# Token shift of the layer input: from column offsets at the split to a DMA in the token layout, by groups of four tiles

### Which function is being tuned?

```python
def shift_token(t):                      # second half of the features comes from the token before
    t1, t2 = jnp.split(t, 2, axis=-1)
    t2 = jnp.pad(t2, ((0, 0), (1, 0), (0, 0)))[:, :-1]
    return jnp.concatenate([t1, t2], axis=-1)

def _layer(x, wqkv, qs, ksc, wo, lg, lb, w1, b1, w2, b2):
    h = shift_token(x)
    q, k, v = heads of (h @ wqkv)        # 8 heads of 64
    q, k = rotary_xpos(l2norm(q) * qs, l2norm(k) * ksc)
    o = local_attention(q, k, v)         # window of 64, looks one window back
    x = x + o @ wo
    h = layernorm(shift_token(x)) * lg + lb
    a, g = jnp.split(h @ w1 + b1, 2, axis=-1)
    return x + (a * gelu(g)) @ w2 + b2

x = x + 0.5 * layers(layernorm(x))       # DEPTH = 2 layers, n = 1024, dim = 128
x = x + causal_attention(layernorm(x))
x = x + 0.5 * layers(layernorm(x))
```

### What does the change do?

Before the first tile of each group, the sync engine now moves four tiles of `y` into `shifted`, the second 64 features one token further; the last token of the first group of a layer goes through a small `carry` buffer to the second. TensorE transposes the four shifted tiles into one bank, ScalarE and VectorE each make hi and lo with one instruction of 128x512, and `hT_hi` and `hT_lo` hold exactly one group. The feed-forward shift uses the same helper. The product with `wo` goes into the bank that `oT` was in, which stays taken until `attend`; it is announced by a semaphore of its own. Costs and biases of the planner change, so the orders on all engines change.

```diff
-H_SLOTS, K_SLOTS = 3, 3
+K_SLOTS = 3
+SHIFTS = 5
...
+    def layer_input(self, s, f, age):
+        add = self.add
+        m = f * GROUP
+        source = [("i_norm", s, f) if layer_of(m) == 0 else ("ff_add", s, f - GROUPS)]
+        add("in_shift", s, f, "SP", 350, source, age)
+        add("xT", s, f, "PE", 440, [("in_shift", s, f)] + [(j, s, m - 1) if m else None for j in "qkv"], age, ["xT"])
+        add("hi", s, f, "ACT", 490, [("xT", s, f)], age)
+        add("lo", s, f, "DVE", 610, [("hi", s, f)], age)
...
-        add("xT", s, m, "PE", 115, [("i_norm", s, g) if layer_of(m) == 0 else ("ff_add", s, g - GROUPS),
-                                       lane("q", lane2), lane("k", lane2), lane("v", lane2)], age, ["xT"])
-        add("hi", s, m, "ACT", 370, [("xT", s, m)], age)
-        add("lo", s, m, "DVE", 480, [("hi", s, m)], age)
...
-        add("wo", s, m, "PE", 910, [("oT", s, m)], age, ["y"])
+        add("wo", s, m, "PE", 895, [("oT", s, m)], age)
...
-        over = ("ff_norm", s, f - 1) if f else None
-        add("ff_shift", s, f, "SP", 300, [("attend", s, m + i) for i in range(GROUP)] + [over], age)
+        add("ff_shift", s, f, "SP", 350, [("attend", s, m + i) for i in range(GROUP)], age)
...
-              "p0": "pT0", "p1": "pT1", "oT": "oT", "y": "attend", "ffT": "nT_lo", "gate0": "gelu0", "gate1": "gelu1",
+              "p0": "pT0", "p1": "pT1", "oT": "attend", "ffT": "nT_lo", "gate0": "gelu0", "gate1": "gelu1",
...
-        self.hT_hi = own("hT_hi", [P, H_SLOTS * P + 1], mybir.dt.float32r)
-        self.hT_lo = own("hT_lo", [P, H_SLOTS * P + 1], mybir.dt.float32r)
+        self.hT_hi = own("hT_hi", [P, GROUP * P], mybir.dt.float32r)
+        self.hT_lo = own("hT_lo", [P, GROUP * P], mybir.dt.float32r)
...
+            def shift_tokens(q, f, carried, signals):
+
+                g = f % GROUPS
+                a = g * GROUP
+                signal = signals[g]
+                up, src = q.shifted[:, a:a + GROUP, 64:128], q.y[:, a:a + GROUP, 64:128]
+                sp.dma_start(q.shifted[:, a:a + GROUP, 0:64], q.y[:, a:a + GROUP, 0:64]).then_inc(signal, 16)
+                sp.dma_start(up[16:128, :, :], src[15:127, :, :]).then_inc(signal, 16)
+                sp.dma_start(up[1:16, :, :], src[0:15, :, :]).then_inc(signal, 16)
+                sp.dma_start(up[0:1, 1:GROUP, :], src[127:128, 0:GROUP - 1, :]).then_inc(signal, 16)
+                if g == 0:
+                    if f:
+                        sp.wait_ge(signals[1], SHIFTS * 16 * (f // GROUPS))
+                    sp.dma_start(carried, src[127:128, GROUP - 1, :]).then_inc(signal, 16)
+                else:
+                    sp.wait_ge(signals[0], SHIFTS * 16 * (f // GROUPS + 1))
+                    sp.dma_start(up[0:1, 0, :], carried).then_inc(signal, 16)
...
+                if stage == "in_shift":
+                    if m * GROUP // TILES % LAYERS == 0:
+                        sp.wait_ge(input_norm.normed_ready, NO["input", s, m] + 1)
+                    else:
+                        sp.wait_ge(ff_added, NO["ff", s, m - GROUPS] + 1)
+                    shift_tokens(q, m, carry[s:s + 1, :], q.in_shifted)
...
-                    if lay == 0:
-                        pe.wait_ge(input_norm.normed_ready, NO["input", s, m // GROUP] + 1)
-                    else:
-                        pe.wait_ge(ff_added, NO["ff", s, m // GROUP - GROUPS] + 1)
+                    pe.wait_ge(q.in_shifted[m % GROUPS], SHIFTS * 16 * (m // GROUPS + 1))
                     b = take_bank(pe, "xT", s, m)
-                    filled(pe.transpose(b[:, 0:P], q.y[:, t, :], ident[:, :]), "xT", s, m)
+                    for i in range(GROUP):
+                        mm = pe.transpose(b[:, i * P:(i + 1) * P], q.shifted[:, m % GROUPS * GROUP + i, :], ident[:, :])
+                    filled(mm, "xT", s, m)
...
-                    b = take_bank(pe, "y", s, m)
+                    b = bank("oT", s, m)
...
-                    filled(mm, "y", s, m)
+                    mm.then_inc(wo_ready, 1)
...
+                    act.activation(q.hT_hi[:, :], b[:, :], ACT.Copy).then_inc(hi_ready, 1)
...
+                    dve.wait_ge(hi_ready, NO["in", s, m] + 1)
+                    dve.tensor_tensor(q.hT_lo[:, :], bank("xT", s, m)[:, :], q.hT_hi[:, :].bitcast(fp32),
+                                      ALU.subtract).then_inc(lo_ready, 1)
...
-                    b = wait_full(dve, "y", s, m)
+                    dve.wait_ge(wo_ready, k + 1)
+                    b = bank("oT", s, m)
                     dve.tensor_tensor(q.y[:, t, :], b[:, 0:D], q.y[:, t, :], ALU.add).then_inc(attended, 1)
```

More of the change, by code:

```diff
@@ L31 @@
 RING = 2
-H_SLOTS, K_SLOTS = 3, 3
+K_SLOTS = 3
 V_SLOTS, E_SLOTS = 4, 2
 W1_COLS = HID + N_CHUNKS * P
-SET_UP = 3 + 4 * LAYERS + 2 * LAYERS + 1
+SET_UP = 2 + 4 * LAYERS + 2 * LAYERS + 1
 LOADS = 6
-ZEROED = 2 + 5 * LANES
+SHIFTS = 5
+ZEROED = 2 + 3 * LANES
 def lane_tiles(s):
@@ L69 @@
 FF = [(s, m // GROUP) for s, m in LOCAL if m % GROUP == GROUP - 1]
+IN = [(s, m // GROUP) for s, m in LOCAL if m % GROUP == 0]
 INPUT = [(s, m // GROUP) for s, m in LOCAL if m % GROUP == 0 and m // TILES % LAYERS == 0]
@@ L72 @@
 NO = {}
-for kind, units in (("local", LOCAL), ("global", GLOBAL), ("ff", FF), ("input", INPUT), ("group", G_GROUPS)):
+for kind, units in (("local", LOCAL), ("global", GLOBAL), ("ff", FF), ("in", IN), ("input", INPUT), ("group", G_GROUPS)):
     NO.update({(kind, s, m): k for k, (s, m) in enumerate(units)})
@@ L133, in build @@
                     self.input_norm(s, m, age - 2)
+                if m % GROUP == 0:
+                    self.layer_input(s, m // GROUP, age)
                 self.local_tile(s, m, age)
@@ L153, in input_norm @@
         source += [("i_norm", *INPUT[n - 2]) if n >= 2 else None]
-        add("i_stats", s, g, "DVE", 1040, source, age)
+        add("i_stats", s, g, "DVE", 1300, source, age)
         add("i_rstd", s, g, "POOL", 1400, [("i_stats", s, g)], age)
         add("i_norm", s, g, "DVE", 1030, [("i_rstd", s, g)], age)
+    def layer_input(self, s, f, age):
[6 more added lines that the diff above has]
+        add("lo", s, f, "DVE", 610, [("hi", s, f)], age)
     def local_tile(self, s, m, age):
@@ L172, in local_tile @@
         ring_m = ring and (("mix", *ring[1:]) if ring[0] == "local" else ("g_mix", *ring[1:]))
-        add("xT", s, m, "PE", 115, [("i_norm", s, g) if layer_of(m) == 0 else ("ff_add", s, g - GROUPS),
-                                       lane("q", lane2), lane("k", lane2), lane("v", lane2)], age, ["xT"])
-        add("hi", s, m, "ACT", 370, [("xT", s, m)], age)
-        add("lo", s, m, "DVE", 480, [("hi", s, m)], age)
-        add("q", s, m, "PE", 705, [("lo", s, m), of("tk", two), of("tq", two), of("sums", two)], age, ["q"])
-        add("k", s, m, "PE", 705, [("lo", s, m), of("tk", two), of("tq", two), of("sums", two), ("q", s, m)], age, ["k"])
-        add("v", s, m, "PE", 705, [("lo", s, m), lane("mix", lane3)], age, ["v"])
+        add("q", s, m, "PE", 705, [("lo", s, g), of("tk", two), of("tq", two), of("sums", two)], age, ["q"])
+        add("k", s, m, "PE", 705, [("lo", s, g), of("tk", two), of("tq", two), of("sums", two), ("q", s, m)], age, ["k"])
+        add("v", s, m, "PE", 705, [("lo", s, g), lane("mix", lane3)], age, ["v"])
         add("sq_q", s, m, "ACT", 490, [("q", s, m)], age)
@@ L195, in local_tile @@
         add("kT", s, m, "ACT", 490 if m % K_SLOTS < K_SLOTS - 1 else 770, [("tk", s, m)], age)
-        add("scores", s, m, "PE", 1250, [("qT", s, m), ("kT", s, m), ring_p], age, ["s0", "s1"])
+        add("scores", s, m, "PE", 1260, [("qT", s, m), ("kT", s, m), ring_p], age, ["s0", "s1"])
         add("max0", s, m, "DVE", 640, [("scores", s, m), of("exp1", two)], age)
@@ L206, in local_tile @@
         add("pT1", s, m, "ACT", 490, [("tp1", s, m), ("pT0", s, m)], age)
-        add("mix", s, m, "PE", 1350, [("pT1", s, m), ("v_shift", s, m), of("wo", two)], age, ["oT"])
-        add("oT", s, m, OT_ENGINE, 600, [("mix", s, m)], age)
-        add("wo", s, m, "PE", 910, [("oT", s, m)], age, ["y"])
+        add("mix", s, m, "PE", 1130, [("pT1", s, m), ("v_shift", s, m), of("wo", two)], age, ["oT"])
+        add("oT", s, m, OT_ENGINE, 490, [("mix", s, m)], age)
+        add("wo", s, m, "PE", 895, [("oT", s, m)], age)
         add("attend", s, m, "DVE", 220, [("wo", s, m)], age)
@@ L218, in feed_forward @@
         m = f * GROUP
-        over = ("ff_norm", s, f - 1) if f else None
-        add("ff_shift", s, f, "SP", 300, [("attend", s, m + i) for i in range(GROUP)] + [over], age)
-        add("ff_stats", s, f, "DVE", 1040, [("ff_shift", s, f), ("ff_norm", *FF[n - 2]) if n >= 2 else None], age)
+        add("ff_shift", s, f, "SP", 350, [("attend", s, m + i) for i in range(GROUP)], age)
+        add("ff_stats", s, f, "DVE", 1300, [("ff_shift", s, f), ("ff_norm", *FF[n - 2]) if n >= 2 else None], age)
         add("ff_rstd", s, f, "POOL", 1400, [("ff_stats", s, f)], age)
@@ L234, in feed_forward @@
```

(70 more changed lines are left out.)

### What did one profiled run look like?

How to read it: one execution, slowest core, us unless ns; L and a number is a source line. 1 busy time by engine, 2 the same in 40 slices (tenths; PEclk the granted TensorE clock), 3 DMA queues, 4 the chain that set the end, 5 groups by cost and what they waited for, 6 DMA issues and landing times.

```text
span 1531.4 us, 41083 instructions
## 1 busy us (share of the span) xinstructions
PE 1369.2 (89%) x15240; PEld 1119.7 (73%) x15240; DVE 1249.3 (82%) x2664; ACT 1227.3 (80%) x3896; POOL 1043.3 (68%) x768
## 2 busy tenths in 40 slices
PE   2798899999999999899989898999989999998985
PEld 2587777777877777777777776877777777777864
DVE  5887888879887988789778788978997888878682
ACT  2789888877887788788877888887778878998873
POOL 2887688846654777687766778765667558868471
PEclk9999999999999999999999999999999999999998
DMA  5111101101010101112111121100111111111111
GB/s 186 29 36 26 43 22 29 33 22 25 23 30 22 35 22 36 49 30 56 37 29 39 26 57 29 36 19 22 29 25 29 22 29 29 40 32 26 36 29 28
DMA packets 68594, 53.78 MB, mean 35 GB/s; under 512 B 39216, under 2 KB 51888, under 8 KB 68400
## 3 DMA queue, kind: packets, MB, share of 16 engines
q1 hardware_dynamic: 67536, 50.05, 13.7%
q10 hardware_dynamic: 864, 1.12, 0.2%
HBM read 9.20 MB, written 2.10 MB: 7 GB/s over the span
## 4 chain that ended last, share of the span: by engine, by line
PE 31%; DVE 26%; ACT 20%; POOL 9%; issue 6%; SPq 4%; DMA 4%; POOLq 0%; DVEq 0%; ACTq 0%
ACT probs L875 7%; PE bank L763 4%; POOL inv_norm L1146 3%; DMA shifted<-y 3%; DVE norm L1024 3%; DVE rope_a L1032 3%; PE bank L687 3%; DVE rope_a L1017 3%; DVE rope_b L1019 3%; PE bank L737 3%; PE bank L728 2%; POOL rope_a L1138 2%; PE bank L706 2%; DVE neg_max L1038 2%; ACT pT L882 2%
## 5 line engine op out<-in xcount | busy, mean ns | idle before, releaser
L875 ACT ACTIVATE probs<-bank,neg_max 128x128 f32<-128x128 f32 x1024 | 365.8, 387 | 40.2 <-DVE neg_max L1038 38.5
L1138 POOL TENSOR_TENSOR rope_a<-rope_a,rope_b 128x512 f32<-128x512 f32 x256 | 326.0, 1280 | 100.9 <-DVE rope_b L1019 100.8
L1146 POOL TENSOR_TENSOR inv_norm<-norm,minus_half 128x16 f32<-128x16 f32 x128 | 375.6, 2935 | 10.7
L1152 POOL TENSOR_TENSOR probs<-probs,inv_sum 128x1024 f32<-128x1024 f32 x128 | 243.8, 1905 | 178.4 <-DVE inv_sum L1044 178.3
L875 ACT ACTIVATION_READ_ACCUMULATOR probs<-bank,neg_max 128x1 f32 x1024 | 231.5, 226 | 0.0
L1017 DVE TENSOR_TENSOR rope_a<-bank,cos_t 128x512 f32<-128x512 f32 x256 | 174.1, 680 | 29.7 <-ACT squares L845 28.6
L679 PE MATMUL bank<-wqkv_lo,hT_hi 128*128 128x512 f32 x384 | 182.4, 475 | 13.2 <-DVE rope_b L1019 4.1
L1038 DVE TENSOR_REDUCE neg_max<-bank 128x4 f32<-128x512 f32 x256 | 169.8, 681 | 15.6 <-PE bank L706 14.2
L687 PE MATMUL bank<-ident,rope_a 128*128 128x128 f32 x1024 | 149.8, 283 | 28.2 <-DVE rope_a L1032 26.3
L1032 DVE TENSOR_TENSOR rope_a<-rope_a,bank 128x1024 f32<-128x1024 f32 x128 | 154.9, 1210 | 24.6 <-POOL rope_a L1138 13.2
L1019 DVE TENSOR_TENSOR rope_b<-bank,sin_t 128x512 f32<-128x512 f32 x256 | 174.2, 680 | 0.0
(11 more groups left out here) (123 smaller groups left out, 2958.9 us busy)
## 6 DMA issues: line engine op xcount, KB each, us to landing
v_even<-v_odd SPq DMA_DIRECT2D x240, 128.0 KB, 2.3
shifted<-y SPq DMA_DIRECT2D x32, 128.0 KB
shifted<-y SPq DMA_DIRECT2D x32, 112.0 KB
y<-in_x SPq DMA_DIRECT2D x8, 256.0 KB, 5.8
x<-in_x SPq DMA_DIRECT2D x8, 256.0 KB, 5.4
out_x<-x SPq DMA_DIRECT2D x8, 256.0 KB, 3.1
probs<-in_wqkv SPq DMA_DIRECT2D x1, 768.0 KB, 6.5
pT<-in_wqkv SPq DMA_DIRECT2D x1, 768.0 KB, 8.1
```

The costliest lines, as they stand in the source:

```text
L875: ins = act.activation(probs[:, shared_slot("local", s, m), i, :], b[:, c * P:(c + 1) * P], ACT.Exp, bias=neg_max[:, k % RING, i:i + 1], s ...
L1138: pool.tensor_tensor(rope_a[:, k % RING, cols], rope_a[:, k % RING, cols], rope_b[:, cols], ALU.add).then_inc((added_q, added_k)[j], 1)
L1146: pool.tensor_tensor(inv_norm[:, k % RING, :], norm2[:, k % RING, :], minus_half[:, :], ALU.pow).then_inc(inv_norm_ready, 1)
L1152: pool.tensor_tensor(probs[:, slot, :, :], probs[:, slot, :, :], inv, ALU.mult).then_inc(probs_ready, 1)
```

### What were the times without the change?

| | before |
|---|---|
| time, median of 3 runs | 1535.06 us (1532.64 to 1536.25) |
| profiled execution: its own time / its span | 1533.16 / 1531.4 us |
| granted TensorE clock, mean | 0.978 |
| instructions | 41083 |
| `hT_hi` pieces on ACT (five forms) | 79.4 us |
| `hT_lo` pieces on DVE (five forms) | 85.2 us |
| DMA packets, bytes | 68594, 53.78 MB |

### Faster or slower?

Run time went up by 2.8%.

| | before | after |
|---|---|---|
| time, median of 4 runs each | 1533.85 us (1531.35 to 1536.25) | 1576.39 us (1576.24 to 1584.06) |
| ratio to before, 95% interval | 1 | 1.0284 (1.025 to 1.0318) |
| profiled execution: its own time / its span | 1533.16 / 1531.4 us | 1576.24 / 1574.5 us |
| granted TensorE clock, mean | 0.978 | 0.965 |
| DMA packets | 68594 | 104943 |

What follows compares the result with a forecast made beforehand. No single engine was taken to bound the kernel; the chain passes between PE (31%), DVE (26%) and ACT (20%). 1535 - 28 + 8 = 1515 us, put at 1513 us for fewer small instructions and semaphore steps, range 1490 to 1536.

Steps and rivals of the forecast that it cites:

- The saving: Hi and lo made without pieces: 63 us less on DVE, 60 us on ACT; by chain shares 16 + 12 = 28 us.
- PE keeps all its transposes: At the transposes on TensorE: their number stays, and no time was counted as saved there.
- The step that failed: Input shift before the transposes: five issues per group, source ready four tiles ahead, so counted as hidden, at no cost.
- The fifth issue of the feed-forward shift: Feed-forward shift that DVE waits for: 0.73 us more per group, 23 us over 32 groups, a third charged, 8 us.
- The strongest way to slower: One hT buffer, and shift waits holding back `v_shift`: about 1.2 us per group, 38 us, giving 1553 us; slower had 0.13.

### Why was the prediction wrong?

The main cause of the 44 us is the issuing and landing of small DMAs between a result and its use. With the input shift's five DMAs left out the changed kernel took 1528.4 us in place of 1576.4 us (ratio to the kernel before on the same chip 0.9983 against 1.0284, which is 46 us less); with the added fifth DMA of the feed-forward shift left out it took 1545.6 us (28 us less); with both left out 1501.4 us (ratio 0.9807, 73 us less). The rest of the change is worth 30 us, and the two DMA terms take 73 us from it: 73 - 30 = 43 us slower.

- **The saving came out near its size, in part perhaps by luck.** The prediction took the saving of VectorE and ScalarE times their shares of the chain, 28 us off the time. With both DMA terms removed the kernel is 30 us under the one before. The busy time of the lo pieces fell as forecast, from 85.2 to 21.9 us, and of hi from 79.4 to 19.7 us, though ScalarE's total, in which overlaps count once, fell by 45 us and not by the 60 us charged. That the 30 us come from these alone is not shown: the same runs have new orders, one bank fill fewer, and transposes in a row of four, whose busy time went from 35.8 to 20.5 us where no DMA held them up, which the prediction did not count ("PE keeps all its transposes"). TensorE was busy 1369.2 us before and 1351.7 us with both DMA terms removed.
- **The step that failed: "its source is ready four tiles ahead, so I count it as hidden".** Four tiles ahead in the order of the program is not ahead in time. The source is the norm of the input or, in the second layer, the feed-forward sum of the same tokens from the layer before, at the end of a long pipeline. In the kernel before the first transposes of a group followed it after 2.3 us in the median and after 0.07 us in one example; with the change never under 4.9 us, of which 3.8 us are five issues of the sync engine in a row. Only nine of the 32 groups had their source ready 13 us or more ahead. TensorE's idle time in front of them was 19.0 us before and 49.8 us after, and 6.0 us with the shift left out. This term, put at nothing, is 46 us. The timeline of the kernel before, at the source and the transposes, could have shown the risk.
- **The fifth issue of the feed-forward shift was mis-sized.** The prediction had its length about right, 0.73 us against 0.75 us more from `attend` to the statistics, but charged a third of 23 us, 8 us, because "the two lanes cover the rest". They covered nothing: removed from the changed kernel it gave back 28 us, and added to the kernel before it cost 31 us (1564.7 us, ratio 1.0199), while VectorE's wait moved by 26 and by 31 us. In the kernel before VectorE already sat idle until this shift landed, 30 times for the 32 groups.
- **The strongest way to slower named the wrong carrier.** It put the loss on the single hT buffer and on the shift holding back `v_shift`, 1553 us in all. With that buffer, the shared bank and the new orders all kept, and only the input shift left out, the kernel was not slower than before (0.9983). And `v_shift` shows no sign of being held back to any cost: TensorE's idle time in front of the products that read its result was 8.8 us before and 4.1 us with the change.
- **It is the row of issues more than the transfer.** The sync engine took 0.59 to 0.95 us to issue each of the five, one after the other, 3.8 us in all, and the data was there 1.2 us after the last. With one DMA of all 128 features in place of the five the delay from source to transposes was 2.55 us in the example read, no more than with no shift at all, 0.48 us of it the issue, and the kernel took 1532.8 us, 3 us more than with none. In the changed kernel without its shift 18 of the 32 groups used their source within 5.0 us and only four within 2.5 us; what they lacked adds up to 37 and 4 us, an estimate beside the 46 and 3 us measured. The mirror image, the five DMAs put into the kernel before, cost 109 us (1640.7 us): there 22 groups lacked 82 us together, and the rest is open. The Trainium skill, DMA: Bandwidth & Descriptors, section "Issuing engines are not separate DMA queues", says that the time a sequencer takes to start a DMA is usually small beside the DMA itself. Here one issue of 0.59 us stands against 1.2 us of landing behind it, and for the row of five the measurement is the other way round, 3.8 us of issuing against 1.2 us. The Trainium skill, DMA: Bandwidth & Descriptors, section "Rules for kernel authors", advises to coalesce small transfers into one, and the 43 us between five and one agree.
- **The clock may have taken a part.** TensorE's mean granted clock was 0.965 with the change and 0.980 without its input shift. With levels of 2.4 and 1.2 GHz alone that is 7% of the span against 4% at the lower one. Of the 53 us between the two profiled spans (1574.5 and 1521.6 us), 34 us are idle time of TensorE (1574.5 - 1370.4 against 1521.6 - 1351.5) and 19 us are busy time of the same instructions (1370.4 against 1351.5). How far the clock alone makes these 19 us was not separated, and the profiled execution without the shift was 5 us faster than the median of its runs. The Trainium skill, TensorE: Matmul & The Clock Gate, section "Part 1: The HAM clock gate", says that the clock follows how busy TensorE has been; the direction of these numbers agrees.

### What carries over to other kernels?

Before a step is counted as hidden, look up in the timeline, for every group, how long its source lies ready before its use, and add up what is lacking to the new delay: here the median was 2.3 us before and 4.2 us in the changed kernel without its input shift, a delay of 5.0 us cost 46 us in the changed kernel, and one of 2.5 us cost 3 us. Count a shift by DMA by its issues, 0.5 to 0.95 us each in a row on one queue here, before its bytes; one added row of 256 bytes in a place that an engine already waits for cost 2% here. Less work on two engines that carry 26% and 20% of the chain, 63 and 45 us of their busy time, and what came with it were worth 30 us.

### What did the runs show of the hardware that was not expected?

- The issue of a DMA from the sync engine mostly took 0.5 to 1 us however little it moved: 0.66 us for 128 partitions by 4 rows of 256 bytes, 0.95 us for the same rows from 15 partitions, 0.75 us for three rows, 0.59 us for one row of 256 bytes, and 0.48 us for 128 partitions with 2 KB each in one piece.
- The 128 transposes of 128x128 took 20.5 us of busy time in rows of four (in the changed kernel without its input shift), against 35.8 us in the kernel before, where most stood alone; the mean of one is nearly the same, 286 and 290 ns, so what is saved is their overlap.
